# A fused attention and top-2 expert kernel: order of GpSimd's fills, a third PSUM bank, row numbers by pairs, respread statistics, and final sums on another engine

## What was changed

GpSimd zeroes `yo` (the source of the DRAM clear) after the constants instead of among them, and the waits on `consts` follow. `psY` gets a third place, a bank of `psW` that no step uses after the last projection. The row numbers of two tiles are found together, every second step. The last batch's statistics are put beside other steps, ending four steps later, `rt` goes from step 11 to step 15, and GpSimd's scatters of the last batch stand behind 16 result scatters instead of 12. In the rounds after the loop VectorE makes scaling and residual sum in one operation; ScalarE's scaling and GpSimd's sum go.

```diff
-    ROUTED_AT = 13
+    ROUTED_AT = 17
...
-        trash_at = sb("trash_at", [P, FT])
+        trash_at = sb("trash_at", [P, HALVES, FT])
...
-        beside = [[(SLOTS[0], B - 2), (SLOTS[1], B - 2)]] + [[(name, B - 1)] for name in LAST[:-2]]
-        beside[-1].append(("logits", B - 1))
-        beside += [[(LAST[-2], B - 1), (CHOOSE[0], B - 1)], [(LAST[-1], B - 1), (CHOOSE[1], B - 1)], [], [(SLOTS[0], B - 1)], [(SLOTS[1], B - 1)]]
-        beside += [[(name, HALVES - 1)] for name in CODED]
-        work = {i: [("own", name, None) for name in names] for i, names in enumerate(beside)}
-        work[11] = [("step", NJ, ("rt", B - 1, 0))]
+        beside = {0: [(SLOTS[0], B - 2), (SLOTS[1], B - 2)]}
+        beside.update({i: [(name, B - 1)] for name, i in zip(LAST[:-2], (1, 2, 3, 5, 6, 7, 9, 10))})
+        beside[10].append(("logits", B - 1))
+        beside.update({11: [(LAST[-2], B - 1), (CHOOSE[0], B - 1)], 12: [(LAST[-1], B - 1), (CHOOSE[1], B - 1)], 16: [(SLOTS[0], B - 1)], 17: [(SLOTS[1], B - 1)]})
+        beside.update({18 + n: [(name, HALVES - 1)] for n, name in enumerate(CODED)})
+        work = {i: [("own", name, None) for name in names] for i, names in beside.items()}
+        work[15] = [("step", NJ, ("rt", B - 1, 0))]
...
+        YB = 3
+        last_rt = ("rt", B - 1, 0)
+        psY = [psO[:, 0:D], psO[:, 512:512 + D], psW[:, 1 - number[last_rt] % 2, 0:D]]
...
-            sp.wait_ge(consts, 2)
+            sp.wait_ge(consts, 4)
             clear(0)
...
-            pool.memset(yo[:, :, :], 0.0).then_inc(consts, 1)
             own.settle(pool, pool.memset(ones[:, :], 1.0))
...
             pool.memset(neg_log_s[:, :], -LOG_S).then_inc(consts, 1)
+            pool.memset(yo[:, :, :], 0.0).then_inc(consts, 1)
...
-            for q in range(TAIL, PARTS - 1):
-                fin = fz[q % 4]
-                pool.wait_ge(f_scaled, q - TAIL + 1)
-                pool.tensor_tensor(fin, fin, X[:, q * FP:(q + 1) * FP, :], ALU.add).then_inc(final_ready[q], 1)
...
-                if c > 1:
-                    q = TAIL + c - 2
-                    act.wait_ge(f_scales, c - 1)
-                    for t in range(FP):
-                        ins = act.activation(fz[q % 4][:, t, :], fz[q % 4][:, t, :], ACT.Copy, scale=t_r[:, c - 1, 1, t:t + 1])
-                    ins.then_inc(f_scaled, 1)
...
-            pe.wait_ge(consts, 5)
+            pe.wait_ge(consts, 3)
...
             def down(t, off):
                 pe.wait_ge(hT_ready, t + 1)
-                if t >= 2:
-                    pe.wait_ge(yo_ready, t - 1)
+                if t == YB - 1:
+                    pe.wait_ge(dve_drained, dve_at[("pj", B - 1, 2)])
+                if t >= YB:
+                    pe.wait_ge(yo_ready, t - YB + 1)
...
             def find_rows(t):
 
-                h, i = divmod(t, FT)
-                dve.wait_ge(xin_loaded[t % XINS], 16 * (t // XINS + 1))
-                dest, key = (xin[:, t % XINS, c:c + 1] for c in (D, D + 1))
-                f = rows_f[:, t % 2, :]
-                own.up(dve.tensor_scalar(f[:, 0:1], key, tile_first[:, h, i:i + 1], dest, ALU.not_equal, ALU.add))
-                own.settle(dve, dve.tensor_scalar(f[:, 1:2], key, 0.0, trash_at[:, i:i + 1], ALU.is_equal, ALU.mult))
-                dve.tensor_tensor(rows[:, h, i:i + 1], f[:, 0:1], f[:, 1:2], ALU.add).then_inc(rows_found, 1)
+                for u in range(2):
+                    dve.wait_ge(xin_loaded[(t + u) % XINS], 16 * ((t + u) // XINS + 1))
+                dest, key = (xin[:, t % XINS:t % XINS + 2, c] for c in (D, D + 1))
+                first, trash, found = (v[:, :, :].rearrange("p h i -> p (h i)")[:, t:t + 2] for v in (tile_first, trash_at, rows))
+                f = rows_f[:, t // 2 % 2, :, :]
+                own.up(dve.tensor_tensor(f[:, 0, :], key, first, ALU.not_equal))
+                own.settle(dve, dve.scalar_tensor_tensor(out=f[:, 1, :], in0=key, scalar=0.0, in1=trash, op0=ALU.is_equal, op1=ALU.mult))
+                own.settle(dve, dve.tensor_tensor(f[:, 0, :], f[:, 0, :], dest, ALU.add))
+                dve.tensor_tensor(found, f[:, 0, :], f[:, 1, :], ALU.add).then_inc(rows_found, 2)
 
             def expert_step(t):
                 if t == 0:
                     dve.wait_ge(cleared[HALVES - 1], 16)
-                if t < TILES:
+                if t < TILES and t % 2 == 0:
                     find_rows(t)
...
-                    dve.tensor_copy(yo[:, (t - 1) % OUTS, :], psY[:, (t - 1) % 2, :]).then_inc(yo_ready, 1)
+                    dve.tensor_copy(yo[:, (t - 1) % OUTS, :], psY[(t - 1) % YB]).then_inc(yo_ready, 1)
...
                 if c + 1 < TAIL:
                     mix(TAIL + c + 1).then_inc(mixed, 1)
+                if c > 1:
+                    out_tiles(TAIL + c - 2, t_r[:, c - 1, 1, :])
                 dve.wait_ge(f_root, c + 1)
...
-                if c > 0:
-                    dve.engine_nop().then_inc(f_scales, 1)
```

More of the change, by code:

```diff
@@ L183, in build_program @@
         tile_first = sb("tile_first", [P, HALVES, FT])
-        rows_f = sb("rows_f", [P, 2, 2])
+        rows_f = sb("rows_f", [P, 2, 2, 2])
         rows = sb("rows", [P, HALVES, FT], U32)
@@ L207, in build_program @@
         psX = psS[:, 1, :].rearrange("p (a n) -> p a n", a=2)[:, :, 0:P]
-        psY = psO[:, :].rearrange("p (a n) -> p a n", a=2)[:, :, 0:D]
         x_loaded = [sem(f"x_loaded{b}") for b in range(B)]
@@ L253, in build_program @@
         f_root = sem("f_root")
-        f_scales = sem("f_scales")
         f_added = sem("f_added")
-        f_scaled = sem("f_scaled")
         final_ready = [sem(f"final_ready{q}") for q in range(PARTS)]
@@ L504, in _ @@
             pool.iota(region[:, :], pattern=[[HT * P, E]], base=0, channel_multiplier=0, allow_small_or_imprecise_dtypes=True)
-            pool.iota(trash_at[:, :], pattern=[[TOPK * P, FT]], base=TOPK * HT * P, channel_multiplier=TOPK,
+            pool.iota(trash_at[:, :, :], pattern=[[0, HALVES], [TOPK * P, FT]], base=TOPK * HT * P, channel_multiplier=TOPK,
                       allow_small_or_imprecise_dtypes=True)
@@ L650, in _ @@
                     if J == 0:
-                        act.wait_ge(consts, 4)
+                        act.wait_ge(consts, 3)
                         act.activation(std_f[:, 0:1], eps[:, 0:1], ACT.Sigmoid)
@@ L797, in down @@
                 pe.wait_ge(hT_ready, t + 1)
-                if t >= 2:
-                    pe.wait_ge(yo_ready, t - 1)
+                if t == YB - 1:
+                    pe.wait_ge(dve_drained, dve_at[("pj", B - 1, 2)])
+                if t >= YB:
+                    pe.wait_ge(yo_ready, t - YB + 1)
                 for c in range(IC):
                     w = wdn[:, bass.ds(off + c * D, D)]
-                    ins = pe.matmul(psY[:, t % 2, :], hT[:, t % 2, c * P:(c + 1) * P], w, start=(c == 0), stop=(c == IC - 1))
+                    ins = pe.matmul(psY[t % YB], hT[:, t % 2, c * P:(c + 1) * P], w, start=(c == 0), stop=(c == IC - 1))
                 ins.then_inc(down_done, 1)
```

## What the kernel has to compute

```python
x = x + layernorm(attention(layernorm(x)))       # x: 4 x 1024 x 128; sigmoid scores
x = x + layernorm(ffn(layernorm(x)))

def ffn(x):                                      # E = 8 experts, I = 512, top 2
    weights = softmax(x @ gate_w.T + expert_bias)
    top_w, top_i = top_k(weights, 2)             # normalised to sum 1
    for e in range(E):
        h = gelu(x @ w_up[e].T)                  # 128 -> 512
        out += sparse_w[..., e] * (h @ w_down[e].T)   # 512 -> 128
    return layernorm(out) + x
```

## Where the time went without the edit

| | |
|---|---|
| median of 3 runs | 400.3 us (400.18 to 401.79) |
| the profiled execution's own time | 402.25 us |
| span of the profile | 400.5 us |
| busy: TensorE, VectorE, ScalarE, GpSimd | 326.8, 267.3, 173.0, 148.9 us |
| TensorE busy, 190 to 230 us (mean granted clock) | 34.31 of 40 us (0.91) |
| TensorE busy, 270 to 310 us (mean granted clock) | 40.00 of 40 us (1.00) |
| first matmul starts | 7.21 us |
| starts of down (L802) in the chain of waits, 27 steps apart | 245.67 and 296.98 us |
| first step's up (L793) starts; last down starts | 195.08 us; 360.14 us |

### Profiler output for the unedited kernel

One profiled execution on the slowest core, in us unless ns is written; L12 is line 12 of the kernel. 1 busy time (PEld: TensorE's weight loads), 2 busy tenths in 40 slices (PEclk: granted clock), 3 DMA queues, 4 the chain that ended last, 5 costly groups with the idle time before them and its releaser, 6 DMA issues.

```text
span 400.5 us, 8010 instructions
## 1 busy us (share of the span) xinstructions
PE 326.8 (82%) x2001; PEld 261.5 (65%) x2001; DVE 267.3 (67%) x1331; ACT 173.0 (43%) x398; POOL 148.9 (37%) x176
## 2 busy tenths in 40 slices
PE   2867999989988999999798888999999899990000
PEld 1525566655654666666797878999999799990000
DVE  5277765268889687877698585443343478993893
ACT  1367164424662275745535145334434333340540
POOL 6000000000006710670077777777775433542030
PEclk9996999999999999999999699999999989997555
DMA  4997101992011301113277266777766796646211
GB/s 125 353 424 305 51 3 34 434 424 80 4 50 34 107 20 53 43 53 125 87 219 217 97 204 185 221 232 229 228 219 226 197 306 231 205 130 201 97 53 52
DMA packets 47803, 65.69 MB, mean 164 GB/s; under 512 B 6312, under 2 KB 33200, under 8 KB 46480
## 3 DMA queue, kind: packets, MB, share of 16 engines
q1 hardware_dynamic: 43216, 55.81, 41.1%
q0 software_dynamic: 4544, 9.38, 7.3%
HBM read 15.95 MB, written 28.77 MB: 112 GB/s over the span
## 4 chain that ended last, share of the span: by engine, by line
PE 39%; DVE 29%; issue 12%; POOL 9%; ACT 7%; DMA 2%; DVEq 0%; POOLq 0%; SPq 0%
PE psO L777 8%; POOL results L529 7%; PE psO L802 7%; PE psS L793 7%; PE psW L728 3%; PE psS L688 2%; PE psS L686 2%; PE psS L687 2%; ACT QK L604 2%; DVE bst L873 2%; DVE QK L982 2%; PE psW L748 2%; ACT probs L657 1%; DVE scrap L1159 1%; DVE proj_gate L1000 1%
## 5 line engine op out<-in xcount | busy, mean ns | idle before, releaser
L521 POOL DMA_INDIRECT sorted_x<-rec,slots x64 | 62.3, 974 | 171.1 <-DVEq L1062 152.5
L529 POOL DMA_INDIRECT results<-yo,rows x78 | 76.1, 975 | 46.9 <-DVE yo L1128 34.1
L802 PE MATMUL psO<-wdn,probs 128*128 x624 | 85.5, 281 | 5.2 <-ACT probs L621 2.8
L621 ACT ACTIVATE probs<-psS 128x512 f32<-128x512 f32 x78 | 46.5, 597 | 92.7 <-PE psS L793 91.4
L793 PE MATMUL psS<-xe,w_tile 128*128 128x128 f32 x624 | 85.1, 281 | 0.3 <-ACT xe L624 0.3
L802 PEld LDWEIGHTS psO<-wdn,probs 128*128 128x128 f32 x624 | 77.4, 195 | 7.8 <-issue 7.3
L793 PEld LDWEIGHTS psS<-xe,w_tile 128*128 128x128 f32 x624 | 78.5, 197 | 0.6 <-issue 0.6
L657 ACT ACTIVATE probs<-psS,neg_log_s,r_k 128x1024 f32<-128x1024 f32 x32 | 38.4, 1201 | 60.1 <-PE psS L688 60.1
L777 PE MATMUL psO<-probs,v_gate 128*128 128x512 f32 x128 | 60.2, 593 | 0.0
L1128 DVE COPY yo<-psO 128x128 f32<-128x128 f32 x78 | 22.6, 290 | 46.3 <-PE psO L802 43.0
L686 PE MATMUL psS<-qT_hi,kT_hi 128*128 128x512 f32 x64 | 37.8, 591 | 0.0
(11 more groups left out here) (205 smaller groups left out, 447.8 us busy)
## 6 DMA issues: line engine op xcount, KB each, us to landing
w_tile<-wup SPq DMA_DIRECT2D x78, 256.0 KB
sorted_x<-yo SPq DMA_DIRECT2D x2, 8450.0 KB, 25.7
xin<-sorted_x SPq DMA_DIRECT2D x78, 65.0 KB
X<-in_L_attn_x_dram SPq DMA_DIRECT2D x4, 512.0 KB, 5.7
stage_up<-in_L_ffn_w_up_dram SPq DMA_DIRECT2D x8, 256.0 KB, 3.0
stage_dn<-in_L_ffn_w_down_dram SPq DMA_DIRECT2D x8, 256.0 KB, 3.3
QK<-results SPq DMA_DIRECT2D x4, 512.0 KB, 4.7
v_gate<-results SPq DMA_DIRECT2D x4, 512.0 KB, 5.9
```

The lines of the kernel that those rows point to most:

```text
L521: pool.indirect_dma_start(xs[h][:, :], bass.IndirectOffsetOnAxis(ap=slots[:, h, c, t:t + 1], axis=0), rec[:, h * HT + t, :], None).then_in ...
L529: pool.indirect_dma_start(zs_dram[h][:, :], bass.IndirectOffsetOnAxis(ap=rows[:, h, i:i + 1], axis=0), yo[:, t % OUTS, :], None).then_inc( ...
L621: act.activation(hT[:, t % 2, :], psU[:, t % 2, :], ACT.Gelu).then_inc(hT_ready, 1)
L802: ins = pe.matmul(psY[:, t % 2, :], hT[:, t % 2, c * P:(c + 1) * P], w, start=(c == 0), stop=(c == IC - 1))
```

## Measured

| | median | range |
|---|---|---|
| before | 400.82 us (4 runs) | 400.18 to 401.79 |
| after | 389.68 us (4 runs) | 388.32 to 391.54 |

The account below looks back on a forecast made before the run. The prediction took TensorE as the limit in the expert loop, at 1.90 us an undisturbed step. Its terms, 1.0 + 8.0 + 0.7 + 0.5 = 10.2 us, led from 400.3 to 390.1 us, range 386.5 to 394.0.

Parts of the forecast that it names:

- the four steps of the forecast: Gains forecast at the start (1.0 us), in the expert loop (8.0), in its last steps (0.7) and after it (0.5).
- The start: Before the first matmul: constants end about 3 us earlier, but VectorE's centre_ls would run into the moved fill; 1.0 us gained.
- The first steps of the expert loop: Steps 8 to 20 lose 11.7 us; spread work, rt three steps behind the choice and a third bank return 8.0 us.
- the spread work: Expert loop: VectorE's last-batch statistics, almost without a gap from step 8 to 20, are spread; part of the 8.0 us.
- the pairs: Expert loop: row numbers of two tiles found together save VectorE some 0.15 us a step, counting only in the disturbed steps.
- the packed codes and the exchange of ScalarE's table: Expert loop: these two keep about 3 us of the 11.7 us lost.
- The last steps: End of the expert loop: may give 0.7 us.
- the rounds after the loop: Three GpSimd sums each held a VectorE operation 1.1 us: 3.3 us go, about 2.8 come back, net 0.5 us.
- The rival for a slower time: Later last-batch scatters keep GpSimd behind, tile loads queue, TensorE idles, the clock falls: 404 us; chance of slower 0.05.

## Review

### Why the time was right and its main step was not

The change made the kernel 11.1 us faster (400.82 to 389.68 us), close to the forecast of 390.1 us, but for other reasons than forecast. **Two of the five parts carry it.** Finding the row numbers of two tiles at once, put alone into the kernel before, gave 395.16 us (ratio 0.9857, 0.9808 to 0.9906), about 5.7 us. Taking the final sums off GpSimd gave about 5 us: with them put back into the changed kernel it took 394.84 us (ratio 0.9857, 0.9805 to 0.9909, where the whole change has 0.9723); two stages of the traces show 4.4 us of that, told below. The new order of the last statistics and the third bank added nothing measurable to the total: with both undone in the changed kernel it took 388.21 us (0.9683, 0.9637 to 0.9730).

That the sum came out is in part luck. In the traces the four steps of the forecast gave 0.7, 7.4, 1.5 and 0.7 us, together 10.3, and the end of the program, which was not forecast, 3.5 more. But the traced execution before was 1.4 us slower than the median, and that of the changed kernel 1.4 us faster; so 11.1 us of the 13.9 are left between the medians.

- **The start was forecast at 1.0 us and measured 0.7.** The step held: TensorE's first matmul moved from 7.21 to 6.54 us (6.54 in all six traces with the moved fill), not by the 3 us of the fill, because VectorE's first operation, which TensorE needs too, was held by the moved fill and ran from 2.90 to 6.34 us.

- **The first steps of the expert loop were forecast to give 8.0 us, and the traces show 7.4 (57.00 to 49.61 us from the first matmuls of step 0 to those of step 24). The size was right; the cause was only in part the one named.** The prediction gave the gain to the spread work, the later matmul of the routing ("rt") and the third bank, and to the pairs only 0.15 us a step. The pairs cut VectorE's search from 0.50 to 0.30 us a tile, and alone they brought this stage to 51.92 us, a gain of 5.1 us. With row numbers found tile by tile, the order and the bank together brought it to 50.68 us, a gain of 6.3, of which 1.4 us went again in the step right behind it. Beside the pairs they made it 49.61 us instead of 51.87, one trace each, and nothing of that shows in the total. So the two remedies overlap, and they don't add: VectorE ran nearly without a gap in these steps (busy 20.02 of 22 us from 195 to 217 us before the change), TensorE lost time when VectorE came late with the choice of experts, and either less work or later deadlines gave most of the 7.4 us. About 3 us were forecast to stay lost to the packed codes and the exchange of ScalarE's table; step 23, where the exchange falls after the change, took 5.77 us instead of 1.90, so 3.9 stayed.

- **Part of what the pairs gave back there was the clock.** Before, TensorE was busy 1.54 of the 5 us ahead of the routing's end, and then ran 7 us at a mean granted clock of 0.54, which is nearly all at the lower level, 1.2 of 2.4 GHz: the eight matmuls of an up took 2.02 us from start to end instead of 1.06. With the pairs alone TensorE was busy 1.91 of 4 us at that place, and the clock stayed at 1.00. An estimate from these rows: 7 us at 0.54 do the work of 3.8 us at full clock, so 3.2 of the 5.1 us are the clock's. The prediction had the clock in its loss, behind the late work and rt's wait; with the pairs alone rt still waited 2.02 us instead of 2.23, and the clock didn't fall.

- **The last steps were forecast at 0.7 us, with no cause named for it, and gave 1.5, by the pairs.** From the last step's first matmuls to the first mixing after the loop every kernel with pairs took 10.3 to 10.6 us, with two banks or three; the changed kernel with row numbers found tile by tile took 11.28 and the kernel before 11.87.

- **In the rounds after the loop the forecast was 0.5 us and the traces show 0.7.** The prediction had three VectorE operations held by 1.1 us each beside GpSimd's sums, and so it was: two squares (1.39 and 1.34 us instead of 0.29) and one small operation (1.10 us instead of 0.17), 3.1 us in all where 3.3 were forecast. VectorE's own three sums of 1.13 us came back partly inside its wait for the root. The Trainium skill, "SBUF — State Buffer", section "Who interferes with whom", says that a VectorE instruction with two inputs in SBUF contends with a GpSimd instruction that reads SBUF, and that the later one waits until the other is done; the trace agrees: with the sums back on GpSimd, a square, which takes one tile of SBUF as both its inputs, issued 0.01 us after a sum of 1.26 us took 1.40 us.

- **The end of the program was missed.** The same three sums also cost 3.5 us after all other work. GpSimd's closing instruction, a DRAIN, takes 10.4 to 10.5 us in all eight traces; it begins beside GpSimd's last operation and ends 9.1 us behind that operation's end. Before, that was a sum at 389.8 us, so the DRAIN ended at 400.3 us, 3.5 us after SyncE had seen the last store; in the changed kernel it was a scatter at 353.4 us, and the DRAIN was over at 363.4 us. From VectorE's last operation to the end of the program it took 6.3 us in the three traces with the sums on GpSimd and 2.8 us in the five without. The prediction looked for the price of the sums only where they ran.

- **The rival for a slower time did not come up.** It had GpSimd so far behind after the later scatters that loads queue and TensorE idles. From step 24 to step 77 the changed kernel took 105.49 us, the one before 105.54.

What stays open: with the old order and three banks the kernel took 391.22 us, with the old order and two banks 388.21. The traces show one wait of 2.96 us with matmuls at half speed behind it in the first, and waits of 0.41, 1.52 and 0.51 us at full clock in the second; with intervals of 0.9705 to 0.9866 and 0.9637 to 0.9730 that overlap, it isn't settled that the third bank did it, nor whether the lower clock there comes in every execution. Nor was the time measured with the moved fill alone, or with the sums alone moved in the kernel before.

### What to carry to other kernels

Where an engine off the limit runs almost without gaps beside the limiting one, cut its instructions first (here two tiles an operation, 0.20 us a tile); moving its deadlines and adding buffers treated the same lateness here and added nothing to the total. Before a gain is credited to a schedule, undo all of its parts together: each part undone alone can look needed or useless when another covers for it. And look at what each engine does last: a small operation of GpSimd near the end can hold the end of the program, here through a DRAIN that was over 9.1 us behind it.

### What the runs showed of the hardware

GpSimd's closing DRAIN took 10.39 to 10.51 us in eight traces, behind scatters as behind sums, and ended 9.06 to 9.09 us after its last operation; those of the others took 1.2 us (VectorE), 0.8 us (TensorE), 0.23 us (ScalarE) and 0.01 us (SyncE). The Trainium skill, "VectorE: DVE Perf Modes", section "The DRAIN you can't avoid", puts the boilerplate DRAINs ahead of and behind a program at about 12 ns on all engines. Those at the start of these traces agree, with 0.01 us on four engines, save GpSimd's with 0.19; for the closing ones the measurement decides.

The length of a wait alone doesn't tell whether the clock falls. A wait of 2.96 us (the old order with three banks) was followed by a stretch of 5 us at a mean granted clock of 0.66, and one of 3.21 us (row numbers tile by tile) by 6 us at 0.72; in the kernel before, waits of 1.23 and 2.23 us with one down between them were followed by 7 us at 0.54. But the changed kernel's one wait of 3.62 us, at the same step as that of 3.21 us, was followed by a stretch at 1.00, and so were waits of 0.41, 1.52 and 0.51 us within 6.8 us.

Small VectorE operations differ by their operands. The single-tile search's two operations with one element a partition took 0.27 us with two column operands and 0.20 us with one, in all 78 uses; the operations of the pairs, with two elements a partition and no column operand, took 0.15 to 0.16 us at the median.
